# A first load in two parts, an earlier restart of a 4x4 scaling, four low-rank places and a shifted mixing step

## The diff under test

The first four tiles of x come in two transfers, and the w_qkv load moves from ScalarE's queue into the middle of the x loads. The restart of the 4x4 scaling moves from the head of the mixing stage to the end of the projections, its exponential between the last two copies of v. The maxima of the mixing stage take later places among the halves (FIRST_MAX 7 to 11). The output bias of tiles 5 to 7 is added by GpSimd among the projections and no longer by TensorE. The low-rank factors get four places instead of two. In the last pass of layer 1's attention one mixing step moves from tile group 3 to group 5, and two statistics move.

```diff
@@ layer0_project @@
-            for n in range(4):
-                sp.dma_start(x1[:, TQ * n:TQ * n + TQ, :], ...).then_inc(x_in[n], 16)
+            x_load(0, 2, x_first)
+            x_load(2, 2, x_in[0])
+            x_load(TQ, TQ, x_in[1])
+            sp.dma_start(wqkv, a["w_qkv"]).then_inc(wqkv_in, 16)
+            x_load(2 * TQ, TQ, x_in[2])
+            x_load(3 * TQ, TQ, x_in[3])
...
             rms_of(0)
-            add_bo(2)
+            for t in (2, 3, 4):
+                add_bo(t)
             rstd_of(2)
-            add_bo(3)
-            add_bo(4)
+            for t in (5, 6, 7):
+                add_bo(t)
...
             def stats(n):
-                dve.wait_ge(x_in[n], 16)
                 for t in range(TQ * n, TQ * n + TQ):
+                    if t == 0:
+                        dve.wait_ge(x_first, 16)
+                    elif t == (TQ * n if n else 2):
+                        dve.wait_ge(x_in[n], 16)
                     stat(t)
...
+            dve.wait_ge(logs_ok, 2)
+            after(dve.tensor_tensor(Z[:], Z[:], wide_rows(m.sk_lrow[:]), ALU.add))
+            dve.tensor_tensor(Z[:], Z[:], wide_cols(m.sk_lcol[:]), ALU.add).then_inc(z_ok, 1)
...
-            act.activation(wqkv2_h[:], wqkv, ACT.Copy).then_inc(wq_hi, 1)
             high_xT(0, 1, 2, 3)
+            act.wait_ge(wqkv_in, 16)
+            act.activation(wqkv2_h[:], wqkv, ACT.Copy).then_inc(wq_hi, 1)
...
             take_k(3)
+            for k in range(PARTS):
+                act.wait_ge(factor_ok[k], 1 + EARLY_HALVES)
+            act.activation(m.sk_lrow[:], m.sk_row[:], ACT.Ln).then_inc(logs_ok, 1)
+            act.activation(m.sk_lcol[:], m.sk_col[:], ACT.Ln).then_inc(logs_ok, 1)
             take_vT(3)
+            act.wait_ge(z_ok, 1)
+            act.activation(K[:], Z[:], ACT.Exp)
             take_v(3)
@@ layer0_mix @@
-            between = {0: [(weights, 0)], 1: [(maximum, 2)], 3: [(maximum, 3)], 4: [(gates, 0)], 5: [(later_head, 0)],
-                       6: [(invert, t) for t in range(UQ)]}
+            between = {1: [(maximum, 0), (weights, 0)], 2: [(maximum, 1)], 4: [(maximum, 2)], 6: [(maximum, 3)], 7: [(gates, 0)],
+                       8: [(later_head, 0)], 9: [(invert, t) for t in range(UQ)]}
...
-            weights_max(0)
-            dve.wait_ge(logs_ok, 2)
-            after(dve.tensor_tensor(Z[:], Z[:], wide_rows(lrow[:]), ALU.add))
-            dve.tensor_tensor(Z[:], Z[:], wide_cols(lcol[:]), ALU.add).then_inc(z_ok, 1)
             for k in range(PARTS):
                 dve.memset(part_of(col, k), 1.0).then_inc(factor_ok[k], 1)
-            maximum(0)
-            maximum(1)
+            weights_max(0)
...
-                    if j == 0:
-                        pe.matmul(bank[2 + n][:], m.ones[0:1, :], bo[:], start=True, stop=False)
@@ layer1_inputs @@
-        tw_h = [at(f"tw_h{i}_", 182 + 2 * i, [P, 512], F32R) for i in range(2)]
+        tw_h = [at(f"tw_h{i}_", kb, [P, 512], F32R) for i, kb in enumerate((182, 184, 178, 180))]
...
             def low_rank_low(n):
-                if n >= 2:
-                    dve.wait_ge(main_mm, place_of["lora", TQ * (n - 2) + TQ - 1] + 1)
...
                 if n >= 2:
-                    act.wait_ge(main_mm, place_of["lora", TQ * (n - 2) + TQ - 1] + 1)
-                act.activation(tw_h[n % 2][:], tw[n], ACT.Copy).then_inc(tw_hi, 1)
+                    act.wait_ge(tw_lo, n - 1)
+                act.activation(tw_h[n][:], tw[n], ACT.Copy).then_inc(tw_hi, 1)
@@ layer1_attention @@
-            stats_at = {("turn", 5, 0): (0, 1), ("turn", 5, 2): (2, 3), ("heads", 5): (4, 5), ("turn", 6, 1): (6, 7)}
+            stats_at = {("turn", 5, 0): (0, 1), ("turn", 5, 2): (2, 3), ("heads", 5): (4, 5), ("turn", 6, 0): (6,), ("heads", 6): (7,)}
-                            7: {0: (1, 1, 1), 2: (1, 1, 2), 3: (1, 1, 2), 4: (1, 1, 2)}}
+                            7: {0: (1, 1, 1), 2: (1, 1, 2), 3: (1, 1, 1), 4: (1, 1, 2), 5: (0, 0, 1)}}
```

More of the change, by code:

```diff
@@ L159, in layer0_project @@
         w_in, const, bq_ok = sem("a_w_in"), sem("a_const"), sem("a_bq")
+        x_first, wqkv_in = sem("a_x_first"), sem("a_wqkv_in")
         st_done, mv_done, var_eps, rstd_ok, xn_ok = sem("a_st"), sem("a_mv"), sem("a_var"), sem("a_rstd"), sem("a_xn")
@@ L166, in layer0_project @@
         v_mm, v_ok, lg_mm, lg_ok = sem("a_vmm"), sem("a_v"), sem("a_lgmm"), sem("a_lg")
-        head_done, k_ok = sem("a_head"), sem("a_k")
+        head_done, k_ok, logs_ok, z_ok = sem("a_head"), sem("a_k"), sem("a_logs"), sem("a_z")
         scaled, summed, factor_ok = ([sem(f"a_{n}{i}") for i in range(PARTS)] for n in ("scaled", "summed", "factor"))
         TQ = 4
-        W_LOADS = 3
+        W_LOADS = 2
         HEAD = 5
@@ L184, in _, with x_load @@
         def _(sp):
-            for n in range(4):
-                sp.dma_start(x1[:, TQ * n:TQ * n + TQ, :],
-                             a["x"][512 * n:512 * n + 512, :]
-                             .rearrange("(t p) c -> p t c", p=P)).then_inc(x_in[n], 16)
+            def x_load(t, tiles, ok):
+                sp.dma_start(x1[:, t:t + tiles, :], a["x"][P * t:P * (t + tiles), :].rearrange("(t p) c -> p t c", p=P)).then_inc(ok, 16)
+            x_load(0, 2, x_first)
[4 more added lines that the diff above has]
+            x_load(3 * TQ, TQ, x_in[3])
             sp.wait_ge(w_in, 16 * W_LOADS)
+            sp.wait_ge(wqkv_in, 16)
             for dst, src in ((m.gw1_s, a["w_gate1"]), (m.la_s, a["w_lora_a"]), (m.lb_s, a["w_lora_b"]),
@@ L349, in _ @@
             act.dma_start(wlog[:], a["w_log"]).then_inc(w_in, 16)
-            act.dma_start(wqkv, a["w_qkv"]).then_inc(w_in, 16)
             act.dma_start(small[:], a["small0"]).then_inc(w_in, 16)
@@ L531, in layer0_mix @@
         wbr, wo0 = turned("wbr", [P, D]), turned("wo0", [P, HID])
-        bo = sb("bo0", [1, HID])
         nmax, rsum, rinv = sb("nmax0", [P, NT]), sb("rsum0", [P, NT]), sb("rinv0", [P, NT])
@@ L538, in layer0_mix @@
         scaled, summed, factor_ok = ([sem(f"b_{n}{i}") for i in range(PARTS)] for n in ("scaled", "summed", "factor"))
-        k_ok, factors, logs_ok, z_ok, mix_ok = sem("b_k"), sem("b_factors"), sem("b_logs"), sem("b_z"), sem("b_mix")
+        mix_ok = sem("b_mix")
         xp_ok, xp_mm, xpT_ok, y_mm, y_ok = (sem("b_" + n) for n in ("xp", "xpmm", "xpT", "ymm", "y"))
@@ L547, in layer0_mix @@
         stat, mv, veps, rstd, mhalf = m.stat[0], m.mv[0], m.veps[0], m.rstd[0], m.mhalf[0]
-        RW_MAX, RW_DONE, GATE, LATER_HEAD = 2, 6, 9, 14
+        RW_MAX, RW_DONE, GATE, LATER_HEAD = 2, 5, 8, 13
         TURNS, WEIGHS = ((0, 1, 2), (3, 4), (5, 6), (7,)), ((0,), (1, 2), (3, 4), (5, 6, 7))
-        FIRST_MAX, PER_UNIT, HALVES = 7, 20, 2 * SINKHORN_ITERS - EARLY_HALVES
+        FIRST_MAX, PER_UNIT, HALVES = 11, 20, 2 * SINKHORN_ITERS - EARLY_HALVES
         BY_ACT, SHARE_SLOTS = range(TB - 3, TB), 8
@@ L567, in _ @@
             sp.dma_start(wo0[:], a["w_out0"]).then_inc(w_in, 16)
-            sp.dma_start(bo[:], a["small0"][0:1, 3 + NLOG:SMALL0]).then_inc(w_in, 16)
             sp.wait_ge(m.copied, 16 * m.COPIES)
@@ L579, in _ @@
             pool.memset(mhalf, -0.5).then_inc(half_ok, 1)
-            pool.wait_ge(k_ok, 1)
             with pool.Fori(0, HALVES // 2) as it:
@@ L658, in _ @@
             for t in range(NT - UQ):
-                between.setdefault(FIRST_MAX + PER_UNIT * (t // UQ + 1) + ((1, 1, 3, 4) if t < NT - 2 * UQ else (-3, -3, -1, 0))[t % UQ], []).append((add_heads, t))
-            weights_max(0)
-            dve.wait_ge(logs_ok, 2)
-            after(dve.tensor_tensor(Z[:], Z[:], wide_rows(lrow[:]), ALU.add))
-            dve.tensor_tensor(Z[:], Z[:], wide_cols(lcol[:]), ALU.add).then_inc(z_ok, 1)
+                between.setdefault(FIRST_MAX + PER_UNIT * (t // UQ + 1) + ((1, 1, 3, 4) if t < NT - 2 * UQ else (-4, -4, -3, -2))[t % UQ], []).append((add_heads, t))
             for k in range(PARTS):
                 dve.memset(part_of(col, k), 1.0).then_inc(factor_ok[k], 1)
-            maximum(0)
-            maximum(1)
+            weights_max(0)
             for half in range(HALVES):
@@ L734, in _ @@
         def _(act):
[L735 to L738, removed]
             act.wait_ge(chain, RW_MAX)
@@ L869, in _ @@
                             if unit == 1:
-                                pe.wait_ge(w_in, 48)
+                                pe.wait_ge(w_in, 32)
                             if unit < UNITS:
@@ L904, in _ @@
                     pe.wait_ge(part_ok, NS * (e + 1))
-                    if j == 0:
-                        pe.matmul(bank[2 + n][:], m.ones[0:1, :], bo[:], start=True, stop=False)
-                    pe.matmul(bank[2 + n][:], m.ident[:], slots[:, e % SHARE_SLOTS, :, :].rearrange("p i d -> p (i d)"), start=False,
+                    pe.matmul(bank[2 + n][:], m.ident[:], slots[:, e % SHARE_SLOTS, :, :].rearrange("p i d -> p (i d)"), start=j == 0,
                               stop=j == NS).then_inc(part_mm, 1)
```

(8 more changed lines are left out.)

## The computation

```python
xn = layernorm(x)
x = x + attn0(xn) + ffn0(xn)     # one head of 128, softmax over 1024 keys, output bias bo
xn = layernorm(x)
x = x + attn1(xn) + ffn1(xn)     # 32 heads, 8 kv heads by low-rank down and up products, causal
# ffn0, per token, 4 streams of 128 channels:
x_norm = xn * rsqrt(mean(xn * xn) + eps)
H_res  = sinkhorn(x_norm @ W_res.T + base, 50 iterations, tau=0.1)     # 4x4
H_pre, H_post = softmax(x_norm @ W_pre.T + ..), softmax(x_norm @ W_post.T + ..)
H_res = (1 - g) * I + g * H_res                                       # g = sigmoid(gate)
y = einsum(streams, H_pre) @ W_branch
out_streams = H_res @ streams + H_post * y
# ffn1, per token: a gate picks 2 of 8 experts, with weights w (zero for an expert over its capacity)
out = xn @ weight.T + sum_e (w_e * (xn @ lora_A[e])) @ lora_B[e] / 16
```

## Where the time went without the edit

| | us |
|---|---|
| median of 3 runs (lowest, highest) | 2273.39 (2267.96, 2275.63) |
| profiled execution, time | 2268.7 |
| profiled execution, span | 2266.9 |
| TensorE busy | 2193.0 (97%) |
| VectorE busy | 1543.7 (68%) |
| ScalarE busy | 1068.3 (47%) |
| GpSimd busy | 1015.1 (45%) |
| mixing stage, 84.20 to 223.80: TensorE, VectorE, ScalarE, GpSimd busy | 124.70, 121.55, 88.37, 42.99 |

### Profiler output for the unedited kernel

One profiled execution on the slowest core, in us unless ns is written; L12 is line 12 of the kernel. 1 busy time (PEld: TensorE's weight loads), 2 busy tenths in 40 slices (PEclk: granted clock), 3 DMA queues, 4 the chain that ended last, 5 costly groups with the idle time before them and its releaser, 6 DMA issues. The chain is left out here.

```text
span 2266.9 us, 34679 instructions
## 1 busy us (share of the span) xinstructions
PE 2193.0 (97%) x11190; PEld 1808.7 (80%) x11190; DVE 1543.7 (68%) x3818; ACT 1068.3 (47%) x2282; POOL 1015.1 (45%) x1122
## 2 busy tenths in 40 slices
PE   6898999999999999999998989999999999999998
PEld 5554778888888888888886867888888888888887
DVE  6789666777777777757575575666666666666565
ACT  2466334454545454545453333545454544454454
POOL 5341715353536362848683103444434343435341
PEclk9999999999999999999998999999999999999999
DMA  9600681010111101020202372010101010101000
GB/s 352 224 1 19 240 323 55 29 46 29 45 37 37 40 35 56 19 67 25 68 12 83 131 309 93 10 65 9 65 9 65 9 65 10 64 26 48 28 33 33
DMA packets 70072, 165.26 MB, mean 73 GB/s; under 512 B 4721, under 2 KB 38897, under 8 KB 63346
## 3 DMA queue, kind: packets, MB, share of 16 engines
q1 hardware_dynamic: 69554, 162.95, 20.3%
q10 hardware_dynamic: 432, 1.32, 0.1%
HBM read 113.40 MB, written 72.61 MB: 82 GB/s over the span
## 5 line engine op out<-in xcount | busy, mean ns | idle before, releaser
L1932 DVE TENSOR_TENSOR pT<-psum,pT 128x512 fp32r<-128x512 f32 x576 | 387.4, 688 | 254.1 <-ACT pT L1980 251.8
L1980 ACT ACTIVATE pT<-psum 128x512 fp32r<-128x512 f32 x576 | 330.7, 596 | 312.9 <-PE psum L2041 312.8
L1815 POOL TENSOR_TENSOR probs_even<-probs_even,rinv 128x1024 f32<-128x1024 f32 (+2 forms) x192 | 240.7, 1254 | 519.6 <-DVE rinv L1923 519.6
L1918 DVE CUSTOM_DVE_ANT_0 psum<-psum,causal 128x256 f32<-128x256 f32 (+7 forms) x512 | 386.0, 767 | 33.0 <-PE psum L98 29.0
L1971 ACT ACTIVATE probs_even<-psum,nmax 128x1024 f32<-128x1024 f32 (+3 forms) x256 | 204.2, 798 | 242.2 <-DVE nmax L1918 238.5
L1815 POOL TENSOR_TENSOR probs_odd<-probs_odd,rinv 128x896 f32<-128x896 f32 (+2 forms) x192 | 198.8, 1043 | 258.4 <-DVE rinv L1923 258.4
L96 PE MATMUL psum<-keys,q 128*128 128x512 f32 (+3 forms) x768 | 265.7, 346 | 3.9 <-DVE q L1862 2.8
L2066 PE MATMUL psum<-wo,oT 128*128 128x512 f32 x1024 | 267.7, 404 | 1.4 <-ACT oT L1984 1.4
L98 PE MATMUL psum<-keys,q 128*128 128x512 f32 (+3 forms) x768 | 262.2, 341 | 0.0
L97 PE MATMUL psum<-keys,q 128*128 128x512 f32 (+3 forms) x768 | 262.0, 341 | 0.0
L2053 PE MATMUL psum<-pT,vals 128*128 128x512 f32 x576 | 250.3, 434 | 0.0
(11 more groups left out here) (309 smaller groups left out, 4202.0 us busy)
## 6 DMA issues: line engine op xcount, KB each, us to landing
wq<-wq_copy SPq DMA_DIRECT2D x16, 1024.0 KB, 4.8
k_parts<-kv_out SPq DMA_DIRECT2D x32, 512.0 KB, 3.5
v_parts<-kv_out SPq DMA_DIRECT2D x32, 512.0 KB, 3.5
wo<-wo_copy SPq DMA_DIRECT2D x16, 1024.0 KB, 4.8
keys<-k_parts SPq DMA_DIRECT2D x32, 512.0 KB, 4.3
vals<-v_parts SPq DMA_DIRECT2D x64, 256.0 KB, 3.4
acc<-in_x SPq DMA_DIRECT2D x4, 1024.0 KB, 11.9
xn_later<-xn SPq DMA_DIRECT2D x1, 2048.0 KB, 15.9
```

Of the source, the lines that this page charges most:

```text
L1815: pool.tensor_tensor(p, p, rinv[:, u, h:h + 1].to_broadcast([P, (TB - u) * P]), ALU.mult).then_inc(p_ok, 1)
L1918: dve.tensor_tensor_reduce(out=row, in0=row, in1=causal[:, S - n:S], scale=-1.0, scalar=-2 * MASKED, op0=ALU.add, op1=ALU.min, accum_out=n ...
L1932: dve.tensor_tensor(pT[:, n % PT_SLOTS, 1, :], bank[T_BANK + n % 2], f32(pT[:, n % PT_SLOTS, 0, :]), ALU.subtract).then_inc(t_lo, 1)
L1980: act.activation(pT[:, n % PT_SLOTS, 0, :], bank[T_BANK + n % 2], ACT.Copy).then_inc(t_hi, 1)
```

## Measured

Run time stayed within half a per cent, down by 0.45%.

The changed kernel takes 2263.47 us in the median of 7 runs (2259.65 to 2266.09), the kernel before 2273.74 in 7 (2267.96 to 2276.11). The ratio is 0.9955, with a 95% interval from 0.9944 to 0.9967: 10.3 us faster. Timed once more beside other kernels on another occasion, the same kernel stood at 0.9960 (0.9945 to 0.9975).

What follows compares the result with a forecast made beforehand. TensorE, busy 97% of the span, was taken to set the end, so its idle time and held-up stage boundaries count. Terms 1.2 - 0.8 + 3.5 + 3 + 2 = 8.9 us, kept as 8.5: 2265 us, between 2259 and 2271.

Steps and rivals of the forecast that it cites:

- 1.2 at the start: First x load: with half landing earlier, two of four statistics run ahead; about 1.2 us less, carried through the TensorE-paced projections.
- 0.8 lost at the projections' end: End of the projections: the last v copy comes behind the restart's new exponential, expected to cost 0.8 us.
- 3.5 in the mixing stage: Mixing stage: 4x4 loop starts at once, branch weights come earlier, four halves leave VectorE's full part; 3.5 us gained.
- 3 in the last attention pass: Batch 0's last attention pass: GpSimd's DMA-waiting mixing step goes behind the first normalisation, shortening TensorE's wait; 3 us gained.
- 2 in the low-rank sums: Low-rank places: fourth high copy no longer waits for TensorE's eighth product; about 2 of 2.17 us idle go.
- small new waits: Allowance for unplaced new waits: the summed gain of 8.9 us was cut to 8.5.
- The feared case: Projections' end: table loads and exponential add 4 us, mixing stage returns none, displaced steps delay tiles; 2275 us; slower given 0.05.

## Looking back

### Why the prediction was right in its total and wrong in three of its steps

The forecast was 8.5 us faster, 2265 us; measured were 10.3 us, 2263.47. The sum was of five terms: 1.2 at the start, 0.8 lost at the projections' end by the restart of the 4x4 scaling, 3.5 in the mixing stage, 3 in the last attention pass, 2 in the low-rank sums; 0.4 was taken off for small new waits.

By the traces the main causes of the measured gain are two edits that shorten the mixing stage together, a wait of TensorE that fell by 3.2 us and another of 2.17 us that is gone. Less the 0.8 us at the projections' end they make 7.8 of the 10.3 us; the other 2.5 were not isolated. That the total came near is in part luck: the 1.2 us at the start never came, and what was not counted more than made up for them.

- **Mixing stage, 3.4 us, by two edits together.** From the first scores to the next stage the kernel took 139.7 us before and 136.3 after. The forecast gave this to the earlier restart, by which four halves of the 4x4 loop leave VectorE's tail at the stage's end, and counted the three bias products moved off TensorE as nothing. The mechanism was right: with the maxima alone put four halves earlier again the stage took 139.8 us, at the same granted clock. What failed is the omitted term. With the early restart alone in the kernel before, at the same granted clock as the changed kernel (0.90 and 0.86 in the two windows up to 112 us), the stage stayed at 139.8 us and the kernel at 0.9997 (0.9985 to 1.0009), because in the tail VectorE then waited 1.68 and 1.60 us for TensorE, which made three bias products of 1.12 us there. Without them, but with a late restart, the tail shortened by 0.3 us. VectorE and TensorE each had a tail of nearly the same length. The time of the whole kernel confirms only half of this: the restart alone gained nothing, but putting the restart back lost nothing either (0.9959, against 0.9960 with it).
- **Last attention pass, 3.2 us, as forecast (3).** GpSimd's mixing step that waited for its DMA now stands behind the first normalisation of the probabilities, and TensorE's wait for the third fell from 4.25 to 1.09 us. With the step put back alone the wait was 4.27 us again and the stretch 15.7 us and not 12.5; the kernel stood at 0.9971 (0.9958 to 0.9984) against 0.9960 (0.9945 to 0.9975), so its time alone would not show it.
- **Low-rank places, 2.0 us on the path, as forecast (2).** With four places for the factors the fourth copy no longer waits for TensorE's eighth low-rank product. The stretch up to batch 1's first query product went from 17.3 us (1352.12 to 1369.38) to 15.2. With the old two places put back alone it took 17.2 us, and the kernel stood at 0.9985 (0.9975 to 0.9995). That is 0.0025 above the changed kernel, more than 2 us; the rest was not isolated.

Two further steps missed:

- **The 1.2 us at the start did not carry through.** The forecast took the projections to be paced by TensorE behind its first turn. The first turn of TensorE came 1.10 us earlier, but the ninth tile's turn came at 35.32 us instead of 35.30. The three bias additions moved to GpSimd (3.82 us from 30.71 us on) lie beside VectorE's steps on Z, which then took 0.91 and 0.83 us instead of 0.32 and 0.29. Without these additions they took 0.23 and 0.29 us, and the ninth tile's norm started 2.2 us earlier, 0.3 of it from ahead of these steps. At the projections' end nothing is left: at a like granted clock the first scores stood at 84.38 us with the first load in two parts, the bias on GpSimd and the late restart, and at 84.34 us before. The Trainium skill, "SBUF — State Buffer", section "Who interferes with whom", states that a VectorE instruction with two inputs in SBUF contends with a GpSimd instruction that reads SBUF, and that in a mode in which VectorE uses both ports whoever issues first holds the shared pair for the whole instruction. The rows agree for the subtractions, which have two inputs, and for the reductions on the same Z, which have one and kept their 0.29 us. The scaling has one input too and was stretched, which fits the second statement only if it ran in such a mode; no row shows the mode.
- **The restart's own worth in time was overrated.** At full granted clock it is 2.1 us in the stage (136.0 against 133.9 us) less 0.8 us at the projections' end, where the last v copy came later behind the exponential (TensorE's wait in front of the first scores rose from 0.94 to 1.70 us, as forecast). In time it could not be seen: 0.9960 with it, 0.9959 without, both to about 0.0015.

**TensorE's clock was left out of the sum.** The level between 84 and 100 us was 0.79 in one profile and 1.00 in another of the same old schedule, a difference of 3.3 us before the fourth maximum. Where TensorE had waited 4.25 us the next eight turns took 1.97 us, where it had waited 1.09 they took 1.07; with the early restart alone they took 1.51 us behind a wait of 4.36. The Trainium skill, "TensorE: Matmul & The Clock Gate", Part 1, says that the array's clock is halved when the engine has been idle, and that the moment of the change is not tied to the kernel's start. The traces agree with both: the durations of 1.97 and 1.07 us are nearly as 2 to 1, as the levels of 2.4 and 1.2 GHz are, and the same wait of 1.70 us before the first scores was followed by eight matmuls in 5.37 us in one execution and 3.67 us in another. The changed kernel had a higher mean clock than the kernel before timed beside it (0.9938 over 8 executions, 0.9916 over 19), which by the 1.5 us per 0.001 of the kernel before's executions would be 3.3 us. That is a correlation and not a separate experiment, and part of it may be the same idle times seen twice.

The feared case, two table loads in series that put 4 us on the projections' end, did not come: the first load of 1.28 us fitted into ScalarE's wait for TensorE, and only the second and the exponential stood in front of the last v copy.

### What to carry to other kernels

- When an edit shortens one engine's tail, look up how long the tail of the next engine is. In the traces here an earlier restart shortened the stage by nothing until three bias products (3.4 us of busy time) were taken from TensorE as well, and those alone shortened it by 0.3 us; together it was 3.4 us. Two edits judged one at a time can both be thrown away so.
- Work moved to an idle engine is not free where it slows the engine that paces: look at what VectorE does in the same microseconds before giving GpSimd a large addition.
- For changes of a few tenths of a per cent compare the traces by events of a stage, with the granted clock of each stretch beside them. The total of one profiled execution can be 5 us off its median.

### What the runs showed of the hardware that was not expected

- A scaling of 128x128 on VectorE took 0.23 us alone and 0.91 us beside GpSimd's addition of 128x512 (1.27 us each), a subtraction 0.29 and 0.83 to 0.96 us, a reduction 0.29 us in both.
- The same first eight score matmuls, behind the same wait of 1.70 us, took 5.37 or 3.67 us, with no change to the program.
- The two waits of 1.82 and 2.17 us among the low-rank products left the clock unchanged in two profiles (the stretch to the next stage took 17.3 and 17.2 us). In a third, with the early restart alone, it fell to 0.58 from 1353 to 1357 us, behind the first of the two waits, and the stretch took 20.1 us. With the wait of 1.82 us alone the stretch took 15.2 us in four profiles at full clock, and 16.2 and 16.3 us in two where the clock fell behind it.
